# Value tails of the first attention in strips of 32 rows, two pairs of heads weighed at a time

### What is the reference?

```python
def _L0_xattn_ref(Q, K, V, W_q, W_k, W_v, W_o):
    q = (Q @ W_q).reshape(B, Sq, 16, 64).transpose(0, 2, 1, 3)
    k = K @ W_k
    v = V @ W_v
    scores = jnp.einsum('bhqd,bkd->bhqk', q, k) / jnp.sqrt(jnp.float32(64))
    scores = jnp.where(causal[None, None], scores, -1e9)
    attn = jax.nn.softmax(scores, axis=-1)
    out = jnp.einsum('bhqk,bkd->bhqd', attn, v)
    return out.transpose(0, 2, 1, 3).reshape(B, Sq, 1024) @ W_o

x = x + _L0_xattn_ref(_layernorm(x), ctx, ctx, ...)
x = x + _L0_ffn_ref(_layernorm(x), w1, b1, w2, b2)
...
```

### What does the change do?

The tail of each pair gets a strip of its own of 32 rows (26 used, the rest zeroed once by GpSimd), so that four pairs fill 128 rows. A tail matmul reads only its pair's strip; the value tile for tails is then the same for all pairs of a group (128 columns, where it was four times as many). Pairs are weighed two at a time: first the main matmuls of both pairs and both batches, then the tails, with the two pairs (two strips, two output banks) by turns. The order of the steps on all engines follows: pairs 0 and 1 at step 6, 2 and 3 at step 7, projection of 0 and 1 at step 8 and of 2 and 3 behind the loop, then pairs 4 and 5, pairs 6 and 7, and the projections of 4 to 7.

```diff
-        vtail = [m.split(f"vtail{b}", [P, GROUP, P]) for b in range(B)]
+        vtail = [m.split(f"vtail{b}", [P, P]) for b in range(B)]
-        tails = [m.sb(f"tails{h}", [P, B, NC, TAILS]) for h in range(2)]
+        tails = [m.sb(f"tails{h}", [P, B, NC, P]) for h in range(2)]
+        STRIP = P // GROUP
+        WEIGHED = {6: (0, 1), 7: (2, 3), 10: (4, 5), 11: (6, 7)}
...
-            def weigh_values(t):
-                h, k = divmod(t, GROUP)
+            def weigh_values(pair):
+                h = pair[0] // GROUP
 
                 pe.wait_ge(pt_lo, tail_unit(h) + 1)
-                if t == 0:
+                if h == 0:
                     pe.wait_ge(vals_ready, 4 * B)
-
-                if t < 6:
-                    at_least(pe, ot_lo, t - 1)
-                    if t == 1:
-                        pe.wait_ge(q_ready, HP)
-                else:
+                    pe.wait_ge(q_ready, HP)
+
+                at_least(pe, ot_lo, pair[0])
+                if pair[0] == 6:
                     pe.wait_ge(ex_ready, HEADS * HP)
+                for t in pair:
+                    for b in range(B):
+                        cols = slice(b * N, (b + 1) * N)
+                        for n, (a, c) in enumerate(PASSES):
+                            nc.tensor.matmul(out_bank(t)[:, cols], vmain[b][a][:, :], pT[t % PTS][c][:, cols], start=b == 0 and n == 0, stop=False)
                 for b in range(B):
-                    out, cols = out_bank(t)[:, b * N:(b + 1) * N], slice(b * N, (b + 1) * N)
+                    cols = slice(b * N, (b + 1) * N)
                     for n, (a, c) in enumerate(PASSES):
-                        nc.tensor.matmul(out, vmain[b][a][:, :], pT[t % PTS][c][:, cols], start=n == 0, stop=False)
-                    for n, (a, c) in enumerate(PASSES):
-                        last = nc.tensor.matmul(out, vtail[b][a][0:TAILS, k, :], tailT[h][c][0:TAILS, cols],
-                                                start=False, stop=n == 2)
-                last.then_inc(pv_done, 1)
+                        for t in pair:
+                            rows = slice(t % GROUP * STRIP, t % GROUP * STRIP + STRIP)
+                            done = b == B - 1 and n == 2
+                            last = nc.tensor.matmul(out_bank(t)[:, cols], vtail[b][a][rows, :], tailT[h][c][rows, cols], start=False, stop=done)
+                            if done:
+                                last.then_inc(pv_done, 1)
...
-            for s in range(LAG_P + GROUP):
+            for s in range(HP + LAG_T):
...
-                if here(s - LAG_P):
-                    project(s - LAG_P, range(B))
-                if here(s - LAG_V):
-                    weigh_values(s - LAG_V)
-
-            for t in range(LAG_P + GROUP - LAG_V, HP):
-                weigh_values(t)
+                if s in (6, 7):
+                    weigh_values(WEIGHED[s])
+                if s == 8:
+                    project(0, range(B))
+                    project(1, range(B))
+            project(2, range(B))
+            project(3, range(B))
+            weigh_values((4, 5))
+            weigh_values((6, 7))
             for b in range(B):
                 for t in range(GROUP, HP):
                     project(t, (b,))
...
# on ScalarE (round_heads) and VectorE (split_heads)
-                if here(s - LAG_V):
-                    round_heads(s - LAG_V)
+                for t in WEIGHED.get(s, ()):
+                    round_heads(t)
...
# on GpSimd
-                    nc.gpsimd.tensor_tensor(vtail[b][part][0:TAILS, :, :].rearrange("p j (h e) -> p (j h) e", e=dk),
-                                            fp32_of(v_one[b][part][0:TAILS, 1, :]).unsqueeze(1).to_broadcast([TAILS, 8, dk]),
-                                            st.tail_mask[0:TAILS, 0:8].unsqueeze(2).to_broadcast([TAILS, 8, dk]), ALU.mult).then_inc(vals_ready, 1)
+                    nc.gpsimd.tensor_tensor(vtail[b][part][:, :].rearrange("p (h e) -> p h e", h=2),
+                                            fp32_of(v_one[b][part][:, 1, :]).unsqueeze(1).to_broadcast([P, 2, dk]),
+                                            st.strip_mask[:, :].unsqueeze(2).to_broadcast([P, 2, dk]), ALU.mult).then_inc(vals_ready, 1)
...
+            nc.gpsimd.memset(v_tail[:, :, :], 0.0).then_inc(v_clear, 1)
+            for h in range(2):
+                nc.gpsimd.memset(tails[h][:, :, :, :], 0.0).then_inc(tails_clear, 1)
```

More of the change, by code:

```diff
@@ L307, in attention0 @@
         pos_in = m.sem("pos_in")
-        v_in, v_hi, v_lo = m.sem("v_in"), m.sem("v_hi"), m.sem("v_lo")
+        v_in, v_hi, v_lo, v_clear, tails_clear = m.sem("v_in"), m.sem("v_hi"), m.sem("v_lo"), m.sem("v_clear"), m.sem("tails_clear")
         c_ready, raw2_in = m.sem("c_ready"), m.sem("raw2_in")
@@ L320, in attention0 @@
         block = st.block
-        LAG_T, LAG_V, LAG_P = 2, 6, 8
-        STEPS = HP + LAG_P
+        LAG_T = 2
+        STEPS = 2 * HP
+        STRIP = P // GROUP
+        WEIGHED = {6: (0, 1), 7: (2, 3), 10: (4, 5), 11: (6, 7)}
         def here(t):
@@ L378, in _ @@
             sp.wait_ge(st.val0_done, 1)
+            sp.wait_ge(v_clear, 1)
             for h in range(8):
-                sp.dma_start(v_tail[TAIL * h:TAIL * h + TAIL, :, :], val[MAIN:SK, :, :]).then_inc(v_in, 16)
+                at = h // 2 * STRIP + h % 2 * TAIL
+                sp.dma_start(v_tail[at:at + TAIL, :, :], val[MAIN:SK, :, :]).then_inc(v_in, 16)
             sp.wait_ge(v_in, 128)
@@ L470, in transpose_tails @@
                         at = (b * NC + q) * P
-                        last = nc.tensor.transpose(t_bank[u % 2][0:TAILS, at:at + P], tails[h][:, b, q, :], st.ident[:, :])
+                        last = nc.tensor.transpose(t_bank[u % 2][:, at:at + P], tails[h][:, b, q, :], st.ident[:, :])
                 last.then_inc(t_psum, 1)
-            def weigh_values(t):
-                h, k = divmod(t, GROUP)
+            def weigh_values(pair):
+                h = pair[0] // GROUP
                 pe.wait_ge(pt_lo, tail_unit(h) + 1)
-                if t == 0:
+                if h == 0:
@@ L586, in round_tails @@
                 act.wait_ge(t_psum, u + 1)
-                nc.scalar.copy(tailT[h][0][0:TAILS, :], t_bank[u % 2][0:TAILS, :]).then_inc(pt_hi, 1)
+                nc.scalar.copy(tailT[h][0][:, :], t_bank[u % 2][:, :]).then_inc(pt_hi, 1)
             def round_heads(t):
@@ L672, in split_tails @@
                 dve.wait_ge(pt_hi, u + 1)
-                nc.vector.tensor_tensor(tailT[h][1][0:TAILS, :], t_bank[u % 2][0:TAILS, :], fp32_of(tailT[h][0][0:TAILS, :]),
+                nc.vector.tensor_tensor(tailT[h][1][:, :], t_bank[u % 2][:, :], fp32_of(tailT[h][0][:, :]),
                                         ALU.subtract).then_inc(pt_lo, 1)
@@ L700, in _ @@
                         invert(HEADS * s + h)
-                if here(s - LAG_V):
-                    split_heads(s - LAG_V)
+                for t in WEIGHED.get(s, ()):
+                    split_heads(t)
                 if 2 <= s + 2 < PIECES:
@@ L729, in split_values @@
                     pool.wait_ge(v_in, 144)
[L730 to L733, removed]
+                raw = (val[:, b, :], v_tail[:, b, :])
+                for k in range(2):
+                    nc.gpsimd.tensor_copy(v_one[b][0][:, k, :], raw[k]).then_inc(v_hi, 1)
+                for k in range(2):
                     pool.wait_ge(v_hi, 2 * b + k + 1)
-                    nc.gpsimd.tensor_tensor(v_one[b][1][0:rows, k, :], raw[k], fp32_of(v_one[b][0][0:rows, k, :]),
-                                            ALU.subtract).then_inc(v_lo, 1)
+                    nc.gpsimd.tensor_tensor(v_one[b][1][:, k, :], raw[k], fp32_of(v_one[b][0][:, k, :]), ALU.subtract).then_inc(v_lo, 1)
             def lay_out_main(b):
@@ L758, in weigh @@
                 e, w = ex[n % RING][:, :, :], rinv[n % RING][:, :].unsqueeze(2)
-                at = ((t % GROUP) * HEADS + h) * TAIL
+                at = t % GROUP * STRIP + h * TAIL
                 main = prob[t % PROBS][:, :, :, h * MAIN:(h + 1) * MAIN].rearrange("p b q k -> p (b q) k")
@@ L763, in weigh @@
                 nc.gpsimd.tensor_tensor(tail, e[:, :, MAIN:SK], w.to_broadcast([P, B * NC, TAIL]), ALU.mult).then_inc(p_ready, 1)
+            nc.gpsimd.memset(v_tail[:, :, :], 0.0).then_inc(v_clear, 1)
+            for h in range(2):
+                nc.gpsimd.memset(tails[h][:, :, :, :], 0.0).then_inc(tails_clear, 1)
+            pool.wait_ge(tails_clear, 2)
             pool.wait_ge(st.const_in, 16)
@@ L1970, in build @@
         st.mu = m.split("mu", [P, DC, ES])
-        st.consts = m.sb("consts", [P, P + PAIR + 2 + H + H // DC])
+        st.consts = m.sb("consts", [P, P + PAIR + 4 + H + H // DC])
         st.ident, st.causal_raw = st.consts[:, 0:P], st.consts[:, P:P + PAIR]
@@ L1974, in build @@
         at = P + PAIR
-        st.head_mask0, st.tail_mask, st.head_mask1 = st.consts[:, at:at + 2], st.consts[:, at + 2:at + 2 + H], st.consts[:, at + 2 + H:]
```

(4 more changed lines are left out.)

### What does the profiler show before the change?

How to read it: one execution, slowest core, us unless ns; L and a number is a source line. 1 busy time by engine, 2 the same in 40 slices (tenths; PEclk the granted TensorE clock), 3 DMA queues, 4 the chain that set the end, 5 groups by cost and what they waited for, 6 DMA issues and landing times.

```text
span 158.4 us, 3434 instructions; the slowest of 8 cores (156.6 to 158.4 us)
## 1 busy us (share of the span) xinstructions
PE 146.2 (92%) x1216; PEld 131.8 (83%) x1216; DVE 110.7 (70%) x270; ACT 95.1 (60%) x282; POOL 80.8 (51%) x142
## 2 busy tenths in 40 slices
PE   7996898999899999999999999978998999889992
PEld 7986776778698999999999999957997889679861
DVE  0417747988897754978682675698999669775772
ACT  3014468889966686703766557498999333468610
POOL 1220704799967457024099979569897622400000
PEclk9999999999999999999999999999999999999999
DMA  4896000642100071001236000199230000000012
GB/s 108 182 321 229 6 7 6 148 176 103 33 4 0 0 223 46 0 0 37 40 70 196 4 0 2 26 223 260 78 76 6 4 0 0 0 2 4 2 65 72
DMA packets 12001, 10.94 MB, mean 69 GB/s; under 512 B 5752, under 2 KB 10408, under 8 KB 11856
## 3 DMA queue, kind: packets, MB, share of 16 engines
q1 hardware_dynamic: 11408, 10.01, 22.9%
q10 hardware_dynamic: 576, 0.71, 1.5%
HBM read 9.42 MB, written 0.52 MB: 63 GB/s over the span
## 4 chain that ended last, share of the span: by engine, by line
PE 62%; DVE 13%; POOL 7%; DMA 7%; ACT 5%; issue 4%; ACTq 1%; DVEq 0%; POOLq 0%
PE att_p_bank L507 8%; PE ffn_o_bank L1785 7%; DMA early_w_raw<-in_wkv 7%; PE ffn_h_bank L1765 5%; PE att_q_bank L430 4%; POOL att_prob L1566 2%; PE att_s_bank L908 2%; ACT att_ex L574 2%; PE att_t_bank L462 2%; PE att_s_bank L449 2%; PE att_o_bank L1388 2%; PE att_o_bank L490 2%; DVE att_rsum L1476 2%; PE att_p_bank L449 1%; PE att_q_bank L492 1%
## 5 line engine op out<-in xcount | busy, mean ns | idle before, releaser
L1426 ACT ACTIVATE att_ex<-att_s_bank,att_mx 128x77 f32<-128x77 f32 x64 | 16.1, 385 | 2.4 <-DVE att_mx L1471 2.3
L762 POOL TENSOR_TENSOR att_prob<-att_ex,att_rinv 128x256 f32<-128x256 f32 x16 | 10.3, 643 | 6.7 <-DVE att_rinv L662 6.6
L236 POOL TENSOR_SCALAR all_var_eps<-all_mean_var 128x2 f32<-128x2 f32 x8 | 1.8, 222 | 21.6 <-DVE all_mean_var L231 21.5
L1566 POOL TENSOR_TENSOR att_prob<-att_ex,att_rinv 128x256 f32<-128x256 f32 x16 | 9.9, 618 | 3.4 <-DVE att_rinv L1486 3.4
L151 PE MATMUL pro_spare_ps<-all_ones 128*128 128x128 f32 x68 | 10.5, 331 | 1.0 <-POOL all_ones L140 1.0
L151 PEld LDWEIGHTS pro_spare_ps<-all_ones 128*128 128x128 f32 x68 | 10.3, 246 | 1.0 <-POOL all_ones L140 1.0
L227 DVE BATCH_NORM_STATS2 all_stats<-all_x 128x6 f32<-128x256 f32 x16 | 6.0, 415 | 6.0 <-DMA all_x<-in_x 5.9
L656 DVE TENSOR_REDUCE att_rsum<-att_ex 128x4 f32<-128x308 f32 x16 | 7.6, 474 | 3.5 <-ACT att_ex L574 3.3
L507 PE MATMUL att_p_bank<-att_wo_hi,att_oT_hi 128*128 128x256 f32 x32 | 9.4, 295 | 0.0
L1765 PE MATMUL ffn_h_bank<-all_xT_hi,ffn_w_w_hi 128*128 128x256 f32 x32 | 9.3, 291 | 0.0
L1785 PE MATMUL ffn_o_bank<-ffn_w_w_hi,ffn_hT_hi 128*128 128x256 f32 x32 | 9.1, 284 | 0.2 <-DVE all_mu_unit L1879 0.2
(11 more groups left out here) (371 smaller groups left out, 566.2 us busy)
## 6 DMA issues: line engine op xcount, KB each, us to landing
all_raw<-in_L_ffn_w SPq DMA_DIRECT2D x3, 1024.0 KB, 7.5
all_raw<-in_wq SPq DMA_DIRECT2D x4, 256.0 KB, 10.5
all_raw<-in_wo SPq DMA_DIRECT2D x1, 1024.0 KB, 12.9
all_raw<-in_L_ffn_w SPq DMA_DIRECT2D x2, 512.0 KB
all_xn<-in_L_xattn_w_kv SPq DMA_DIRECT2D x1, 512.0 KB, 4.1
out<-moe_y SPq DMA_DIRECT2D x4, 128.0 KB, 1.9
all_val_tail<-all_val SPq DMA_DIRECT2D x8, 52.0 KB
all_x<-in_x ACTq DMA_DIRECT2D x1, 256.0 KB, 5.3
```

What stands on the lines that cost most here:

```text
L762: nc.gpsimd.tensor_tensor(main, e[:, :, 0:MAIN], w.to_broadcast([P, B * NC, MAIN]), ALU.mult).then_inc(p_ready, 1)
L1426: last = nc.scalar.activation(ex[n % RING][:, r, :], s_bank[n % BANKS][:, r * SK:(r + 1) * SK], ACT.Exp, bias=mx[n % BANKS][:, r:r + 1], * ...
L1566: nc.gpsimd.tensor_tensor(main, e[:, :, 0:MAIN].rearrange("p (i h) k -> p i h k", i=2), w.to_broadcast([P, 4, MAIN]).rearrange("p (i h) k ...
```

### What were the times without the change?

| what | value |
|---|---|
| median of 3 runs | 160.42 us (160.39 to 161.55) |
| the profiled execution | 160.48 us, span of its slowest core 158.4 us |
| spans of the cores | 156.6 to 158.4 us |
| PE (TensorE matmul) busy | 146.2 us (92%) |
| DVE (VectorE) busy | 110.7 us (70%) |
| ACT (ScalarE) busy | 95.1 us (60%) |
| POOL (GpSimd) busy | 80.8 us (51%) |
| granted TensorE clock | 1.0 on the slowest core |

### What was expected?

TensorE was taken to bound the first attention: 3.4 us saved (2.8 + 0.6) less waits of about 2.0 and 0.2 ends it 1.2 us earlier, perhaps 0.5 reaching the FFN. Predicted 159.8 us, a gain of 0.6, range 158.2 to 161.3.

### Faster or slower?

Change in run time: +2.0%.

| what | before | after |
|---|---|---|
| median | 160.81 us | 164.31 us |
| ratio | | 1.0204, 95% interval 1.0139 to 1.0268 |
| the profiled execution | span 158.4 us | 163.97 us, span 162.2 us |
| granted clock of the cores | 0.999 to 1.0 | 0.977 to 1.0 |

The change made the kernel 2.0% slower; 159.8 us (158.2 to 161.3) had been forecast. One of the four runs after took 171.78 us with four cores at a mean clock of 0.87 to 0.88; it counts in the median and not in the ratio. In the kernel after, L493 is the main matmul of the weighing, L500 the tail matmul, L515 the projection; L603 rounds the weighed values, L688 splits them; L642 and L647 split the output weights and the FFN's weights, L729 is the addition to x.

The account below looks back on a forecast made before the run.

Parts of the forecast that it names:

- The new wait costs 2.0 us: First attention, ahead of pairs 6 and 7: TensorE idles about 2.0 us until pairs 4 and 5 are rounded and split.
- the same wait ahead of pairs 2 and 3: First attention: TensorE's wait there is mostly hidden by scores and transposes, costing say 0.2 us.
- The strips save 2.8 us: Weighing in the first attention: 48 tail matmuls, 5.7 us, run two abreast in two strips, saving some 2.8 us.
- score matmuls of 0.066 us each: Attention scores: sixteen matmuls of alternating 64-row halves take 1.05 us, taken as a sign that strips run two abreast.
- 1.2 us earlier: End of the first attention: TensorE finishes about 1.2 us earlier, though not all of that arrives.
- The addition to x moves to about 68 us, 0.8 later, and 0.5 us of gain is left: VectorE after pair 7's split: three FFN splits delay the addition from 67.23; FFN transposes start perhaps 0.5 us earlier, not 1.2.
- The last value tile's wait of 0.6 us goes away: Weighing: GpSimd's tail tiles shrink to a quarter of their columns, removing TensorE's 0.6 us wait.
- The strongest way to a slower end: Tail matmuls: strips don't overlap, each still costs 0.118 us, new 2 us wait against 0.6 saved: about 161.8 us.

### Why was the prediction wrong?

The forecast was a gain of 0.6 us, 159.8 us; the kernel measured 164.31, 2.0% slower. **The main cause: the changed kernel makes TensorE wait about 2.0 us, ahead of pairs 6 and 7, for the roundings and splits of pairs 4 and 5, and within 1.5 us behind that wait its granted clock falls from 1.0 to 0.5 (from 2.4 to 1.2 GHz) on five of eight cores, for 3.4 us on two of them and 6.8 on three.** With this wait alone taken out, the kernel took 161.22 us, a ratio of 0.9991 (0.9943 to 1.004) to the kernel before, against 1.0204 with it. With the wait kept and filled with 16 useless matmuls it took 162.87 us (1.0084, 1.0044 to 1.0125): the half clock by itself is some 1.2 points of the 2.0%, the wait the rest.

But the clock is not the whole miss. Measured from a core's first query matmul to the FFN's first down matmul, the forecast had the FFN 0.5 us earlier than before. The core that kept its clock had it 1.9 us later, and the five cores that lost it 3.4 us later. Of the 3.9 us between forecast and outcome the half clock is 1.5; the other 2.4 are terms of the sum that were mis-sized.

- *The new wait costs 2.0 us.* Its place and its length were right: 2.02 us measured, two roundings of 0.6 and a split of 0.7 with the steps between. The 0.2 us allowed for the same wait ahead of pairs 2 and 3 were 0.2. **The first step that failed is to have charged an idle TensorE with the time that it stands and with nothing else: the half clock behind the wait, put at nothing, cost 1.5 us on five of eight cores.** Behind the wait a matmul of 256 columns cost 0.213 us instead of 0.118, on the slowest core through the tails of pairs 6 and 7 and much of the projection. In the changed kernel the late addition to x holds the FFN too and hides part of that; with two of VectorE's FFN splits moved ahead, the FFN's first down matmul came 3.0 us later on the cores at half clock than on cores of the same execution that kept it. The Trainium skill, "TensorE: Matmul & The Clock Gate", in the section "What's actually happening", has the throttled clock as the default that activity releases, with 1.2 and 2.4 GHz as the two states to be seen; the trace agrees, the stretches at rest in either state show 0.50 and 1.00.
- *Not every core falls.* With the same wait, core 3 of the changed kernel kept its clock. But the slowest of eight cores counts, and in each of the three runs of the changed kernel that its ratio counts at least three cores show a mean clock below 0.98; what decides which cores fall stays open.
- *The strips save 2.8 us.* **This term is the second step that failed: it came to some 1.6 us.** That two strips run abreast was right: both pairs' tail matmuls start at the same time, 0.115 us a couple. But the reason given for it, score matmuls of 0.066 us each, does not carry it, so this came right by luck: these matmuls have only 77 columns. The kernel before:

```profile
44.21 1.12 PE L449 MATMUL att_s_bank<-all_key,att_qT 64*128 64x77 f32 x16
```

By the column they cost 0.86 ns, and a tail matmul of 256 columns in 0.118 us costs 0.46, so this row shows no gain from running abreast. The size was wrong because entering and leaving the strips costs some 0.1 us a step at four steps of each block (0.20 to 0.22 between starts instead of 0.118). Without the wait, four pairs took 4.96 us, from 56.61 to 61.57; before, pair by pair without the projections between, 5.77. That is 0.8 us for four pairs, and, as an estimate by the same step, 1.6 for eight. The Trainium skill, "TensorEngine Tiling (Array Packing)", section "Key Properties", says that changing the tiling mode drains TensorE; the 0.2 us at each border fit that, and no run takes it apart. Together with the wait for the second group's tails, which the forecast did not have (0.33 us), TensorE ended the attention 0.4 us later than before on the core that kept its clock, where 1.2 us earlier had been forecast.
- *The addition to x moves to about 68 us, 0.8 later, and 0.5 us of gain is left.* The mechanism was right: the three FFN splits end up behind that of pair 7 and hold the addition. **Its size, the third step, was too small:** on the core that kept its clock the addition came 2.5 us later after the first query than before, and TensorE waited 0.7 us for the layer norm and 0.6 for the split of its transposes. An addition 0.8 us later would not have left a gain either: where it holds the FFN, the first down matmul stands 11.75 us behind it (64.96 - 53.21 on that core), and before it stood 12.4 behind (62.99 - 50.61 on core 0), so that only 0.6 us of slack were there. With the wait filled and two of the splits moved ahead, the addition came 2.0 us earlier than with the wait filled alone, and 1.5 us came back. Moving them while the wait stayed idle brought 163.85 us: on a core at half clock for 6.8 us, TensorE's own projections hold the addition.
- *The last value tile's wait of 0.6 us goes away.* Right: the tiles took 0.40 us instead of 1.04, and the wait is not there.
- *The strongest way to a slower end* was given as strips that don't overlap. They did overlap; the way that came to pass was not on the list.

What stays open: 1.2 us of the 3.8 between the spans of the slowest core before and after lie behind its last computed result. Such a late end shows on three of eight cores of the changed kernel, but also on cores of the kernel without the wait, and no run isolates it.

### What carries over to other kernels?

Price a new wait of TensorE by its length and, beside it, by the matmuls that follow it at half speed, should the clock fall: here 2.0 us of idling cost these 2.0 and, on five of eight cores, 1.5 us more, and up to 3.0 more where nothing else held the FFN. When work is grouped in twos, look at what the second group waits for, and whether it needs it: here one condition, taken over from the pairs whose banks are used twice, was not needed by pairs 6 and 7, which have banks of their own. And when one engine's work is bunched, what other work of that engine is pushed behind it counts as well.

### What had not been expected of the hardware

The half clock came after the 2.02 us wait on five of eight cores, and in two others (2 and 7) from 72 us on, behind a wait of 0.7 us for the FFN's layer norm. With the wait filled or taken out, two cores each still fell at 69 to 74.5 us, where TensorE waits 0.7 and 0.6 us; with the wait filled and the two splits ahead there is no wait over 0.3 us in that stretch, and none of eight did. In the kernel before, a wait of 0.6 us for the last value tile, at 41 us, left the clock of all eight cores at 1.0. So the length of one wait does not by itself tell whether the clock falls, and these runs leave open what does.

VectorE's last two splits of the output weights took 1.53 us together before, when GpSimd had just ended its large product of the relative bias. In the changed kernel they came earlier, beside that product, and both engines took longer. VectorE:

```profile
50.05 0.68 DVE L642 TENSOR_TENSOR att_wo_lo<-all_raw,att_wo_hi 128x512 fp32r<-128x512 f32 x1
...
51.25 2.97 DVE L642 TENSOR_TENSOR att_wo_lo<-all_raw,att_wo_hi 128x512 fp32r<-128x512 f32 x2
```

GpSimd, whose product had taken 2.28 us:

```profile
50.03 2.84 POOL L798 TENSOR_TENSOR att_ex<-att_w_rel,att_rel_rows 128x1232 f32<-128x1232 f32 x1
```

The Trainium skill, "SBUF — State Buffer", section "Who interferes with whom", says that a VectorE instruction with two inputs in SBUF contends with a GpSimd instruction that reads SBUF. The trace fits that for the later two splits, but the one at 50.05 us took 0.68 us though the product had begun at 50.03; the two engines were not run apart, so the cause is not shown. VectorE then had no gap up to its split of the second group's tails, and TensorE waited 0.33 us for that ahead of pairs 4 and 5.
